# A four-layer graph network on one core: narrower count windows, another order at the end of the count stage, and another split of the last attention heads

## The diff under test

The window of a quad is `q + q // 4 + 3` nodes where it was `q + 10`: 3 where it was 10 for the first quad, 41 as before for the last. The widths and first nodes follow it (an iota pattern, and two more small DVE instructions), and so do the weights by which the parts of h are spread. The one-hots of the lower bits of quads 25 and 30 go from ACT to DVE. At the end of the count stage four filling matmuls go, the last column block of the attention weights (`attention_columns(3)`) goes behind the turned tiles 1 and 0, and tile 1 waits for six tiles of h where it waited for seven. At the end of the kernel ACT takes the first multiplication of head 6 (`scaled_sum(LAST - 1, t)`, eight small instructions) from DVE, DVE combines head 5 ahead of the first row statistics where it did so behind them, and output tile 7 is stored ahead of tile 6.

```diff
@@ -42,16 +42,16 @@
 NC = GROUP // P
 QC = 4
 NQ = E // (QC * P)
-WIN0 = 10
-KEYS = NT * (NQ - 1 + WIN0)
+WIN0 = 3
+KEYS = NT * (NQ - 1 + (NQ - 1) // 4 + WIN0)
 RING = 5
 LOOK = 3
 H_FROM = 2
 H_TO = 29
 LO_TURN = 16
 WARM = (9, 3, 6, 3)
-FILL_FROM, FILL = 29, (1, 4, 6)
-COLUMNS_AT = {28: (0,), 29: (1,), 30: (2,), 31: (3,)}
+FILL_FROM, FILL = 29, (1, 6)
+COLUMNS_AT = {28: (0,), 29: (1,), 30: (2,)}
 H_BANKS = (2, 3, 4, 5, 2, 3, 4, 5)
 XT_NODES = ((0, P), (P, HALF), (HALF, N))
 ZERO_ACT, ZERO_POOL = 5, 6
@@ -62,7 +62,7 @@
 CT_FIRST = 3
 EVICTED = (1, 2, 0, 3, 4, 5, 6, 7)
 LOW_AFTER = 2
-MORE_ACT = 25
+LO_LATE = (16, 19, 22, 25, 28, 30, 31)
 WINDOW_BANKS = (0, 1, 6, 7)
 
 WSCALE = 64.0
@@ -99,6 +99,7 @@
 W3_BANK = (4, 5, 0, 1, 4, 5, 4, 5)
 UV_BANK = (2, 3, 6, 7, 2, 3, 2, 3)
 NORM_ACT, NORM_DVE = (0, 1, 2, 3, 4, 5, 6), (7,)
+OUT_ORDER = (0, 1, 2, 3, 4, 5, 7, 6)
 DENSE_BANK = (6, 7, 0, 1, 2, 3, 4, 5, 6, 7, 0, 1, 6, 7, 0, 1)
 DENSE_BEFORE = {8: 0, 9: 1, 10: 2, 11: 3, 12: 8, 13: 9, 14: 10, 15: 11}
 EARLY = EARLY_UNITS
@@ -106,7 +107,7 @@
 
 
 def window(q):
-    return q + WIN0
+    return q + q // 4 + WIN0
 
 
 def user_before(banks, t):
@@ -193,7 +194,7 @@
         tmpi = cst[0:NG].rearrange("p a b -> p (a b)").bitcast(I32).rearrange("p (f e) -> p f e", e=GROUP)
         e_dst, e_src, i_hi, i_lo = (tmpi[:, i, :] for i in range(4))
         f_rel, f_off, f_bad, f_lo, f_place, f_key, f_cell, f_far = (tmp[:, i, :] for i in range(4, 12))
-        row_i = sb("row_i", [NG, 2], I32)
+        row_i = sb("row_i", [NG, 3], I32)
         width = sb("width", [NG, 1], F32)
         top = sb("top", [NG, 1], F32)
         base = sb("base", [NG, 1], F32)
@@ -299,14 +300,15 @@
             return chunks(t, q).unsqueeze(1).broadcast_to([P, n, QC])
 
         def lo_by_act(q):
-            return q > 1 and (q % 2 == 0 if q < LO_TURN else q % 3 != 1 or q == MORE_ACT)
+            return q > 1 and (q % 2 == 0 if q < LO_TURN else q not in LO_LATE)
 
         def h_bank(t):
             return H_BANKS[t]
 
         def h_parts(q):
             def upto(i):
-                return NT * KT * sum(37 + j for j in range(H_FROM, i)) // sum(37 + j for j in range(H_FROM, H_TO))
+                return NT * KT * sum(27 + window(j) for j in range(H_FROM, i)) // sum(
+                    27 + window(j) for j in range(H_FROM, H_TO))
 
             return range(upto(q), upto(q + 1)) if H_FROM <= q < H_TO else ()
 
@@ -371,7 +373,7 @@
             sp.wait_ge(S["wx_done"], NT)
             for h in range(2):
                 sp.dma_start(uf[:, h], u_rows[h:h + 1].broadcast_to([P, N])).then_inc(S[f"uf_in{h}"], 16)
-            for t in range(NT):
+            for t in OUT_ORDER:
                 if t in NORM_ACT:
                     sp.wait_ge(S["out_act"], NORM_ACT.index(t) + 1)
                 else:
@@ -383,7 +385,7 @@
         @block.gpsimd
         def _(pool):
             pool.iota(row_i[:, 0:1], [[0, 1]], base=0, channel_multiplier=1).then_inc(S["cols"], 1)
-            pool.iota(first_i[:, 1, :].rearrange("p (q two) -> p q two", two=2), [[-1, NQ], [0, 2]],
+            pool.iota(first_i[:, 1, :].rearrange("p (o q two) -> p o q two", q=4, two=2), [[-5, NQ // 4], [-1, 4], [0, 2]],
                       base=N - WIN0, channel_multiplier=0).then_inc(S["cols"], 1)
             pool.memset(zero[:], 0.0).then_inc(S["cols"], 1)
             pool.memset(first_i[:, 3, 0:LEFT_GROUP], 0).then_inc(S["cols"], 1)
@@ -730,6 +732,13 @@
                 act.wait_ge(S["x_added"], LAST - 3)
                 for t in range(NT):
                     scaled_sum(LAST - 2, t)
+                act.wait_ge(S["head_done"], LAST)
+                act.wait_ge(S["x_added"], LAST - 2)
+                for t in range(SPLIT):
+                    scaled_sum(LAST - 1, t)
+                act.wait_ge(S["head_done"], LAST + 1)
+                for t in range(SPLIT, NT):
+                    scaled_sum(LAST - 1, t)
                 act.wait_ge(S["head_done"], LAST + 2)
                 for t in range(*LAST_BANKS[0]):
                     scaled_sum(LAST, t)
@@ -920,17 +929,16 @@
                                        cst[:, j, t * P:(t + 1) * P], id16[:])
                 return ins
 
-            pe.wait_ge(S["cst_left"], 3)
-            fill(FILL[1])
             pe.wait_ge(S["cst_left"], NT // 2)
-            pe.wait_ge(S["acc0"], NT - 1)
-            pe.wait_ge(S["h_lo"], NT - 1)
+            pe.wait_ge(S["acc0"], H_BANKS.index(CT_BANKS[1], 4) + 1)
+            pe.wait_ge(S["h_lo"], H_BANKS.index(CT_BANKS[1], 4) + 1)
             ct_block(1).then_inc(S["ct_done"], 1)
             pe.wait_ge(S["win_free"], NG - 3)
             ct_block(0).then_inc(S["ct_done"], 1)
+            attention_columns(3)
             pe.wait_ge(S["win_free"], NG - 2)
             ct_block(2).then_inc(S["ct_done"], 1)
-            fill(FILL[2])
+            fill(FILL[1])
 
             pe.wait_ge(S["far_in"], 2)
             with pe.If(flag(pe, 0)):
@@ -1284,7 +1292,10 @@
 
             dve.memset(blank, 0.0).then_inc(S["blank_in"], 1)
             dve.wait_ge(S["cols"], 2)
-            link(ts(row_i[:, 1:2], row_i[:, 0:1], 1, None, ALU.arith_shift_right))
+            ts(row_i[:, 1:2], row_i[:, 0:1], 1, None, ALU.arith_shift_right).then_inc(S["wide_in"], 1)
+            ts(row_i[:, 2:3], row_i[:, 0:1], 3, None, ALU.arith_shift_right).then_inc(S["wide_in"], 1)
+            dve.wait_ge(S["wide_in"], 2)
+            link(tt(row_i[:, 1:2], row_i[:, 1:2], row_i[:, 2:3], ALU.add))
             ts(width[:], row_i[:, 1:2], float(WIN0), None, ALU.add).then_inc(S["prep"], 1)
             ts(top[:], row_i[:, 1:2], -1.0, float(N - WIN0), ALU.mult, ALU.add).then_inc(S["prep"], 1)
             ts(low[:], row_i[:, 0:1], float(LEFT_GROUP), float(HALF), ALU.is_ge, ALU.mult).then_inc(S["prep"], 1)
@@ -1689,10 +1700,8 @@
                     o = ps[:, 2 + b0:2 + b1, 0:nb * YW].rearrange("p a (b d) -> p a b d", b=nb)
                     c = comb[:, h % 2, t0:t1, :]
                     c4 = c.rearrange("p (a b) d -> p a b d", b=nb)
-                    qh = qc[:, h, t0:t1].rearrange("p (a b) -> p a b", b=nb)
                     dve.wait_ge(S["head_done"], LAST + n)
-                    dve.wait_ge(S["x_added"], LAST - 2)
-                    link(tt(c4, o[:, :, :, 0:DH + 1], qh.unsqueeze(3).broadcast_to([P, b1 - b0, nb, DH + 1]), ALU.mult))
+                    dve.wait_ge(S["scaled"], NT + t1)
                     link(tt(c4, c4, o[:, :, :, DH + 1:YW], ALU.subtract))
                     link(tt(c, c, dense[:, t0:t1, h, :], ALU.add))
                     link(dve.reciprocal(rdf[:, 0, t0:t1], c[:, :, DH]))
@@ -1706,7 +1715,7 @@
                     c = final[:, t0:t1, :]
                     dve.wait_ge(S["head_done"], LAST + 2 + b)
                     if b < 2:
-                        dve.wait_ge(S["scaled"], NT + t1)
+                        dve.wait_ge(S["scaled"], 2 * NT + t1)
                         link(tt(c, c, o[:, :, DH + 1:YW], ALU.subtract))
                         link(tt(c, c, dense[:, t0:t1, LAST, :], ALU.add))
                     else:
@@ -1759,11 +1768,11 @@
                         combine_close(CLOSE_AT[n])
                     if n in OPEN_AT:
                         combine_open(OPEN_AT[n])
+                combine_scaled(LAST - 2)
+                combine_close(LAST - 2)
                 dve.wait_ge(S["x_added"], LAST - 2)
                 for t in range(NT):
                     dve.bn_stats(st8[:, t, 0:6], xcur[:, t, 0:STAT_COLS[1]])
-                combine_scaled(LAST - 2)
-                combine_close(LAST - 2)
                 head_split(0, 0, SPLIT)
                 head_split(1, SPLIT, NT)
                 last_sum(0)
```

## The computation

```python
edge_index = jnp.stack([src, dst])
x = _layernorm(x + L0(x, edge_index))   # relu of dw[0] h + dw[1] A h + dw[2] A A h + dw[3] A A A h, h = x W + b, A = normalized adjacency, edges both ways
x = _layernorm(x + L1(x, src, dst))     # segment_sum(x[src], dst) @ W.T + b
x = _layernorm(x + L2(x, edge_index))   # x wc + segment_mean((x wn)[dst], src) + bias
x = _layernorm(x + L3(x, edge_index))   # 8 heads of graph attention: leaky relu, segment softmax over dst, 64 features each
```

## Baseline

| | before |
|---|---|
| median of 3 runs | 387.64 us (387.5 to 387.76) |
| the profiled execution | 387.49 us, span 385.6 us |
| PE busy | 370.9 us (96%) |
| DVE busy | 280.7 us (73%) |
| ACT busy | 236.8 us (61%) |
| POOL busy | 99.7 us (26%) |
| granted TensorE clock, mean | 0.991 |

### One profiled run, no edit

How to read it: one execution, slowest core, us unless ns; L and a number is a source line. 1 busy time by engine, 2 the same in 40 slices (tenths; PEclk the granted TensorE clock), 3 DMA queues, 4 the chain that set the end, 5 groups by cost and what they waited for, 6 DMA issues and landing times.

```text
span 385.6 us, 7754 instructions
## 1 busy us (share of the span) xinstructions
PE 370.9 (96%) x2744; PEld 218.4 (57%) x2744; DVE 280.7 (73%) x606; ACT 236.8 (61%) x404; POOL 99.7 (26%) x91
## 2 busy tenths in 40 slices
PE   8899999999999999999999999999999999999980
PEld 3455585544444444444444444444568889999980
DVE  8999988559985773216755445553995979999994
ACT  8999968587622355212651111468877999999125
POOL 3002000098800468000990000367300000121120
PEclk9999999999999999999999999999999999999996
DMA  5970050033000000000452000134203113110006
GB/s 164 385 231 0 1 197 24 3 111 106 2 0 1 0 2 3 0 2 0 83 97 41 0 0 2 27 70 83 43 1 114 56 54 110 58 57 3 2 3 223
DMA packets 27976, 22.72 MB, mean 59 GB/s; under 512 B 19553, under 2 KB 20769, under 8 KB 27937
## 3 DMA queue, kind: packets, MB, share of 16 engines
q1 hardware_dynamic: 27072, 19.06, 17.0%
q10 hardware_dynamic: 864, 3.15, 2.4%
HBM read 15.87 MB, written 2.13 MB: 47 GB/s over the span
## 4 chain that ended last, share of the span: by engine, by line
PE 86%; DVE 6%; ACT 4%; issue 1%; DMA 1%; SPq 0%; DVEq 0%
PE ps L796 22%; PE ps L1197 9%; PE ps L1138 8%; PE ps L1039 7%; PE ps L1080 7%; PE ps L993 7%; PE ps L1002 7%; PE ps L843 6%; PE ps L968 4%; PE ps L983 4%; PE ps L864 3%; DVE cts L1649 2%; ACT cts L514 2%; PE ps L884 1%; PE ps L919 1%
## 5 line engine op out<-in xcount | busy, mean ns | idle before, releaser
L796 PE MATMUL ps<-big,xTs 128*128 128x512 f16 x384 | 84.3, 379 | 0.0
L796 PEld LDWEIGHTS ps<-big,xTs 128*128 128x128 f16 (+1 forms) x384 | 37.0, 98 | 43.5
L711 ACT ACTIVATE big<-big,uvt 128x1024 bf16<-128x1024 f32 x55 | 58.8, 1151 | 0.0
L612 ACT ACTIVATE big<-xcur,nmr,rstd (+1 forms) x24 | 19.5, 814 | 33.5 <-DVE nmr L1480 33.5
L443 POOL TENSOR_TENSOR big<-xcur,big x16 | 18.5, 1154 | 60.3 <-ACT xcur L613 59.3
L843 PE MATMUL ps<-big,xTs 128*128 128x512 f32 x64 | 32.4, 603 | 0.0
L460 POOL TENSOR_TENSOR xcur<-xcur,c 128x512 f32<-128x512 f32 (+2 forms) x8 | 8.8, 1104 | 88.3 <-DVE c L1683 86.3
L1138 PE MATMUL ps<-big,cst 128*128 128x260 f16 x256 | 29.8, 275 | 0.0
L482 ACT ACTIVATE big<-ps 128x512 f16<-128x512 f32 (+1 forms) x16 | 9.3, 584 | 30.9 <-PE ps L796 30.9
L413 POOL TENSOR_TENSOR big<-xTs,big 128x2048 f16<-128x2048 f32 x4 | 16.2, 4079 | 46.5 <-ACT big L482 46.5
L1039 PE MATMUL ps<-cst,big 128*128 128x512 f16 x128 | 27.8, 379 | 0.3 <-issue 0.3
(11 more groups left out here) (225 smaller groups left out, 706.6 us busy)
## 6 DMA issues: line engine op xcount, KB each, us to landing
big<-u_rows ACTq DMA_DIRECT2D x6, 512.0 KB, 3.8
xcur<-in_x SPq DMA_DIRECT2D x1, 2048.0 KB, 17.3
out<-xcur SPq DMA_DIRECT2D x8, 256.0 KB, 2.6
big<-in_W SPq DMA_DIRECT2D x1, 1024.0 KB, 6.0
xTs<-in_xT SPq DMA_DIRECT2D x1, 1024.0 KB, 10.1
big<-in_W3T SPq DMA_DIRECT2D x1, 1024.0 KB, 13.1
xTs<-in_W1T SPq DMA_DIRECT2D x1, 1024.0 KB, 5.5
xTs<-in_wc SPq DMA_DIRECT2D x1, 1024.0 KB, 8.1
```

Of the source, the lines that this page charges most:

```text
L711: act.activation(above[:, a % AHEAD, :], uf[:, h % 2], ACT.Relu, scale=BIG, bias=vb[:, j, h:h + 1]).then_inc(S["above_in"], 1)
L796: return mm(bank, lhs(k)[a], rhs(k)[b], start=start and k == 0 and n == 0, stop=stop and k == KT - 1 and n == 2)
```

## Forecast, written ahead of the run

The prediction took PE to bound almost the whole span, with other engines mattering in the count stage and tail. It summed 1.9 us until the heads, 0.6 tail and 0.2 stores to 2.7 us: 384.9 us, range 383.7 to 386.3.

## Measured

Change in run time: -0.46%.

| | before | after |
|---|---|---|
| median | 387.57 us (387.06 to 387.76, 6 runs) | 385.77 us (385.38 to 386.08, 6 runs) |
| ratio, 95% interval | | 0.9954 (0.9944 to 0.9964) |
| span of the profiled execution | 385.6 us | 383.8 us |
| PE, DVE, ACT busy | 370.9, 280.7, 236.8 us | 369.2, 277.8, 235.4 us |

The kernel is 1.8 us faster, where 2.7 us were forecast: right in direction and inside the range, 0.9 us short of the forecast sum.

The account below looks back on a forecast made before the run.

Parts of the forecast that it names:

- Narrower windows: Count stage, PE's chain from quad 8 on: 60 nodes of width less, 480 columns at about 1.7 ns, 0.8 us.
- the gaps to close: Count stage: with DVE and ACT looser, PE may win some 0.3 us of small gaps.
- a cost on DVE and as some slack for PE: Count stage: DVE takes over two one-hots of 0.42 us; looser ACT and DVE may let PE close small gaps.
- let DVE follow PE: Count stage from quad 8: DVE saves more than PE, less the two one-hots it takes over, so it follows PE.
- The longer prelude: Start of the kernel: the longer prelude on DVE costs about 0.1 us.
- Turned tiles first: Count stage's end: column block (0.98 us) and four fills leave the way to turned tiles; DVE gains its 0.86 us wait.
- The tail: Kernel's end: DVE, alone bounding until the last sums, loses multiplications of 0.57 and 0.30 us; 0.6 us counted.
- the scalings of the last head's first bank: Tail: ACT has room, but delivers the last head's first bank perhaps 0.2 us late.
- The order of the stores: Kernel's end: the changed order of the output stores gains 0.2 us.
- The ways to a slower kernel: DVE ends quads 25 to 31 later, ACT's tail scalings late: about 1 us lost, 388.6 us; chance of slower 0.03.
- just in time: Tail: ACT has room for its added scalings, but delivers head 6 just in time.
- q + 0.25 nodes: Window safety: a group spans about q + 0.25 nodes, leaving room; an edge outside a window would cost far more.

## Afterwards

### Why the prediction held, and where its sum was 0.9 us too large

The kernel became 1.8 us faster (387.57 to 385.77 us) because of three gains in different places. Each of these parts alone, on the kernel before, gave: narrower windows together with two one-hots moved from ACT to DVE 0.6 us (ratio 0.9985, 0.9976 to 0.9994), turned tiles ahead of the last column block 0.8 us (0.9980, 0.9971 to 0.9989), the tail 0.4 us (0.9990, 0.9981 to 0.9999). They add up to the 1.8 us, each known to about 0.35 us either way; everything between the count stage and the heads is PE work that only moved forward. The forecast was 2.7 us.

**Narrower windows: the columns were sized right; the gaps to close were not there, and ACT was left out.** The prediction took PE as the pace of the count stage and counted 480 columns at 1.7 ns, 0.8 us. The window matmuls of quads 8 to 28 in the chain do sum to 8.58 us before and 7.78 us after. It also expected 0.3 us from closed gaps, but before the change PE's chain has no gap between 18.63 and 50.81 us, so there was nothing to close. The float32 parts of h took 0.1 us more, and the stretch shrank by 0.68 us.

What the prediction missed is ACT: it was busy 9.90 us of the 10 from 30 to 40 us, it makes a quad's one-hots in about 1.8 us whatever the window, and nothing in the narrowing touches that. With the narrower windows alone PE ran 0.73 us ahead until quad 26 and then stood waiting for ACT's one-hot (45.39 to 45.98 us), and the kernel did not measurably gain (ratio 0.9997, 0.9988 to 1.0006). Moving two one-hots to DVE alone gave nothing either (1.0001, 0.9992 to 1.0011). Both together gave 0.6 us. The prediction named the moved one-hots as a cost on DVE and as some slack for PE; with the parts of h spread as they now are, they were what made the narrowing pay. DVE had room for them: with the windows alone it waited 1.08 and 0.52 us for PE's window matmuls of quads 29 and 30, and with the one-hots moved as well 0.60 us and nothing.

The narrowing did not have to run into ACT. Before, PE came to quad 27 at 47.00 us, 0.98 us after ACT's one-hot was ready. With the narrower windows it would have come 1.61 us sooner, and 0.86 us of that is one float32 part of h that the new weights put behind quad 27 where it had been ahead of it. With that part left in its old place PE would have come at about 46.25 us, after ACT's one-hot was ready (45.93); this is an estimate from those times. Whether the narrowing with the old spread of h gains without the moved one-hots is open, as no run tried it.

**DVE, always busy, was not the limit.** The prediction let DVE follow PE, and that held. From 30 to 50 us DVE has no idle time before or after. It works behind PE, with work in store: before, it added the first window of quad 28 at about 50.5 us, 2.1 us after PE had begun that quad (48.39); after, at 48.82 us, 1.2 us behind (47.62). Its smaller load shortened that lag and hardly anything else, since at the last windows it waits for PE in both traces (0.19 and 0.20 us before the last pair).

**The longer prelude.** The prediction charged 0.1 us for two more small DVE instructions ahead of the edges. They delay a memset of DVE, which ended at 4.19 us and not at 3.86. The first instruction on the edges then started at 4.12 us, where it had started between 3.97 and 4.08 us in the kernels with the short prelude, in two of them behind a DMA load. Quad 8 started at 18.54 to 18.62 us in the kernels with the longer prelude and at 18.57 to 18.68 us in those without it: the charge cannot be seen.

**Turned tiles first: the mechanism held, 0.71 us for 0.86.** DVE had waited 0.86 us for tiles 1 and 0 while PE did a column block that nobody needed yet. With the block behind them the wait went; 0.13 us between DVE's cast and its next instruction stayed. The prediction was right that the 0.98 us of the block do not come out in full, because DVE's own last window and cast then bound. Leaving out the four fills cost no clock: the granted clock is 1.00 of full speed from 50 to 70 us before and after.

**The tail: 0.28 us for a forecast 0.6.** Two DVE multiplications (0.57 and 0.30 us) went to ACT. The prediction had DVE alone bound this chain until the last sums; that step missed, and two things took most of the gain back. First, head 5's sums now come right behind the masks, sooner than ACT has scaled them: 0.25 us of waiting (no run kept the old order of head 5 with the multiplications moved). Second, the small multiplication that left DVE had been hidden behind POOL. When DVE finishes the first six tiles of head 6, POOL starts to add them to the output, and DVE's next addition, whose two operands both lie in SBUF, never finished before POOL in the traces that have both. In the kernel before:

```profile
369.63 0.93 POOL L460 TENSOR_TENSOR xcur<-xcur,c 128x384 f32<-128x384 f32 x1 [1.32 <-DVE c L1700]
...
369.79 0.29 DVE L1696 TENSOR_TENSOR c<-c,ps 128x130 f32<-128x130 f32 x1
...
370.11 0.60 DVE L1697 TENSOR_TENSOR c<-c 128x130 f32<-128x130 f32 x1
```

The addition took 0.60 us before, ending at 370.71 us, 0.15 us behind POOL's end at 370.56; after, it took 0.92 us, ending 0.15 us behind POOL's end at 368.65. The 0.3 us that were removed ahead of it turned into a longer addition. With POOL's addition left out the same DVE instruction took 0.29 us, and then ACT bound: DVE waited 0.31 us for the scalings of the last head's first bank, which the prediction had put at perhaps 0.2 us.

The Trainium skill, "SBUF — State Buffer", section "Who interferes with whom", states that a DVE instruction with two SBUF inputs contends with a GpSimd instruction that reads SBUF, and that the shared ports are an exclusive lock. The traces agree as far as they go: the addition waits out POOL's, and DVE's instruction just before it, which reads one operand from PSUM and in the kernel before runs wholly beside POOL's, took 0.29 us there and 0.28 us without POOL beside it.

**The order of the stores: 0.2 us forecast, none seen.** From ACT's last layer norm to the end of the span it is 4.0 us before and 4.1 us after, and 4.0 us with the new tail and the old store order. The last store was issued 0.2 us behind that layer norm where it had been 0.4 us behind it, but the end of the span did not follow; the longest time from issue to landing was 3.4 us before and 3.5 us after. The order alone was not tried in the changed kernel, so this term rests on traces.

**The range held** because the gains at both ends came, if smaller, and the PE work between them passed the first on: 1.48 us at the start of layer 0, 1.63 us at the heads (0.16 us of that from a PE gap at 145 us that differs between the profiles of the kernels, 0.11 to 0.56 us, and that no run explains). Against the forecast the sum is 1.47 us for 1.9 until layer 0, 0.28 for 0.6 in the tail, 0.1 us lost for 0.2 gained in the stores, and those 0.16 us, which were not forecast and are luck. The range was also wide: it allowed gains from 1.3 to 3.9 us and would have held without any gain in the tail.

**The ways to a slower kernel did not come about.** DVE began its last cast of the count stage at 55.83 us and not at 56.58. ACT had scaled the first six tiles of head 6 at 364.99 us, 0.69 us before DVE came to them, so they were early and not just in time. The changed kernel's trace has no PE instruction of the slow branch for edges outside a window. (The prediction's q + 0.25 nodes are the span of a quad's first group; by the same working the second spans q + 0.75.)

### What to carry to other kernels

When several engines are all at 99 to 100% in a stage, shrinking the work of two of them gains only up to the point where the third is due: compare, at one quad, when each input is ready and when PE comes to it. Change the load and its split together, as neither half may pay alone, and look at what else the change moves: here a part of h went past the very quad at which PE and ACT met. An instruction removed ahead of one that waits for something else (a shared port, another engine's result) gains nothing; look at whether its successor's duration or end is tied to another engine's end before counting it.

### What was not expected of the hardware

DVE's float32 addition of 128x130 elements with both operands in SBUF took 0.29 us alone and 0.92 to 0.93 us when POOL had begun an addition of 128x384 elements about 0.15 us earlier. DVE's subtraction of the same size with one operand in PSUM took 0.28 to 0.29 us in every kernel, also where it ran wholly beside POOL's addition. The changed kernel shows it once more: the addition of 128x195 elements took 0.43 us beside POOL's next addition, and 0.36 us in the kernel where POOL was out of its way.
